# Recommendation tower: tiles 4 and 5 build their one-hots from TensorE distances and one ScalarE pass

## The diff under test

`MEASURED`, the number of tiles whose one-hots come from distances, goes from 4 to 6. With it `DVE_PACKS` is 0 for tiles 4 and 5, steps 2 and 3 run `distances_of` between the parts of their first layers, and the waits of `transposed_sums` and `second_layer` on ScalarE's passes cover these tiles. In step 1 ScalarE also issues three small DMAs that bring the block numbers of tiles 4 and 5 as rows. In step 3 ScalarE now makes packs 2 to 5 of tile 5 ahead of the copy of the transposed sums. The broadcasts of block numbers are loaded for tiles 6 and 7 alone.

```
-MEASURED = 4
+MEASURED = 6
...
                 for q in ahead[0:first]:
                     onehot_pack(t + 2, q)
                 first_units(t, 0)
-                for q in ahead[first:] if t in LATE else ahead[1:2]:
+                for q in ahead[first:] if t + 2 < MEASURED else ahead[1:2]:
                     onehot_pack(t + 2, q)
+                if t == 1:
+                    act.wait_ge(distances_in_psum, 4 * PACKS)
+                    load_block_rows(act, 4)
                 if prepare and t not in LATE:
                     copy_sums(t + 1)
                 first_units(t, 1)
...
-                if t not in LATE:
+                if t + 2 >= MEASURED:
                     for q in ahead[2:]:
                         onehot_pack(t + 2, q)
```

## What the kernel has to compute

```
x = stack([tbl_f[ids[:, f]] for f in range(32)], axis=1)   # 2048 x 32 x 64
s = sum(x, axis=-1)                                        # one number per sample and field
z = s[:, ROW] * s[:, COL]                                  # all 496 pairs of fields
h = concatenate([z, dense_ctx], axis=1)                    # 2048 x 512
h = maximum(h @ W_top1 + b_top1, 0)                        # 512 x 512
h = maximum(h @ W_top2 + b_top2, 0)                        # 512 x 256
y = h @ W_top3                                             # 2048 x 1
```

## Baseline

| | before |
|---|---|
| time, median of 3 runs | 188.55 us (187.46 to 189.26) |
| profiled execution, time | 188.36 us |
| profiled execution, span | 186.6 us |
| mean granted TensorE clock | 0.982 |
| PE busy | 145.9 us (78%) |
| VectorE (DVE) busy | 119.0 us (64%) |
| ScalarE (ACT) busy | 78.4 us (42%) |
| ScalarE on the 12 packs of tiles 4 to 7 that it makes: Square, Relu | 13.7 us, 13.8 us |
| ScalarE's passes over distances, tiles 0 to 3 (24) | 26.7 us |

### One profiled run, no edit

One profiled execution on the slowest core, in us unless ns is written; L12 is line 12 of the kernel. 1 busy time (PEld: TensorE's weight loads), 2 busy tenths in 40 slices (PEclk: granted clock), 3 DMA queues, 4 the chain that ended last, 5 costly groups with the idle time before them and its releaser, 6 DMA issues.

```text
span 186.6 us, 2448 instructions
## 1 busy us (share of the span) xinstructions
PE 145.9 (78%) x888; PEld 107.0 (57%) x888; DVE 119.0 (64%) x229; ACT 78.4 (42%) x106; POOL 109.7 (59%) x112
## 2 busy tenths in 40 slices
PE   0008990378991989966996679999999999999994
PEld 0004330235761856755575556877878787788883
DVE  4997479926568569955599947637736863651301
ACT  2008990030781025830449126638656664324030
POOL 2877777777777778735774077788777875000000
PEclk9999999999999799998799999999999999999999
DMA  6999999569999999833112062421641011000000
GB/s 205 398 210 282 368 390 302 101 189 329 383 294 380 392 333 343 331 139 125 23 32 54 9 226 76 112 74 22 218 123 32 13 26 32 0 0 0 4 0 2
DMA packets 12449, 30.65 MB, mean 164 GB/s; under 512 B 3510, under 2 KB 7638, under 8 KB 10518
## 3 DMA queue, kind: packets, MB, share of 16 engines
q1 hardware_dynamic: 7872, 26.48, 41.4%
q0 software_dynamic: 3456, 3.55, 8.4%
q10 hardware_dynamic: 1110, 0.48, 1.4%
HBM read 30.21 MB, written 0.13 MB: 163 GB/s over the span
## 4 chain that ended last, share of the span: by engine, by line
PE 45%; DMA 29%; DVE 13%; ACT 5%; issue 4%; SPq 2%; ACTq 1%; DVEq 0%
DMA scan_all<-scan_dram 11%; PE ps_h1b L811 11%; PE ps_others L829 9%; PE ps_h1a L811 9%; DMA rows<-in_tbl 9%; DMA scan_dram<-scan_small 4%; ACT onehot L423 4%; PE ps_look L763 4%; PE ps_pairs L750 3%; DMA block_rows<-block_parts 3%; PE ps_pairs L799 3%; DVE scan_onehot L527 2%; PE ps_look L734 2%; DVE onehot L517 2%; DMA number_and_count<-in_ids_slots 2%
## 5 line engine op out<-in xcount | busy, mean ns | idle before, releaser
L406 POOL DMA_INDIRECT gathered<-in_tbl,index x108 | 109.5, 1014 | 47.1 <-issue 32.0
L811 PE MATMUL ps_h1a<-z,W_sb 128*128 128x256 f32 x128 | 33.0, 401 | 1.9 <-DVE z L579 1.1
L829 PE MATMUL ps_others<-W_sb,h 128*128 128x256 f32 x120 | 31.1, 405 | 0.0
L811 PE MATMUL ps_h1b<-z,W_sb 128*128 128x256 f32 x128 | 30.7, 385 | 0.0
L811 PEld LDWEIGHTS ps_h1a<-z,W_sb 128*128 128x128 f32 x128 | 24.3, 198 | 7.9 <-issue 3.9
L811 PEld LDWEIGHTS ps_h1b<-z,W_sb 128*128 128x128 f32 x128 | 23.3, 190 | 4.2 <-issue 1.5
L829 PEld LDWEIGHTS ps_others<-W_sb,h 128*128 128x128 f32 x120 | 23.4, 205 | 3.3
L590 DVE TENSOR_REDUCE scan_sums<-rows 128x33 f32<-128x2112 f32 x9 | 21.0, 2349 | 5.8 <-DMA W_sb<-in_W 3.9
L423 ACT ACTIVATE onehot<-ps_pairs,number_and_count 128x1024 bf16<-128x1024 f32 x12 | 13.4, 1115 | 20.7 <-PE ps_pairs L750 20.1
L538 DVE SCALAR_TENSOR_TENSOR picked<-row_all,number_and_count,ps_look 128x512 bf16<-128x512 uint8 x24 | 17.7, 741 | 6.3 <-PE ps_look L734 6.3
L750 PE MATMUL ps_pairs<-block_rows,distance_sb 3*128 3x256 bf16 x48 | 9.8, 339 | 14.9 <-DMA block_rows<-block_parts 13.7
(11 more groups left out here) (74 smaller groups left out, 149.6 us busy)
## 6 DMA issues: line engine op xcount, KB each, us to landing
rows<-in_tbl SPq DMA_DIRECT2D x9, 1056.0 KB, 19.4
rows<-in_small_tables SPq DMA_DIRECT2D x6, 1152.0 KB, 8.5
block_all<-block_dram SPq DMA_DIRECT2D x4, 768.0 KB, 11.6
scan_all<-scan_dram SPq DMA_DIRECT2D x5, 384.0 KB, 4.0
gathered<-in_tbl,index POOLq DMA_INDIRECT x108, 4.9
row_all<-row_dram SPq DMA_DIRECT2D x8, 192.0 KB
W_sb<-in_W SPq DMA_DIRECT2D x1, 1024.0 KB, 20.0
ones_sb<-in_ones SPq DMA_DIRECT2D x1, 536.0 KB, 14.6
```

Of the source, the lines that this page charges most:

```text
L406: pool.indirect_dma_start(gathered[:, b, n, :], None, tables[GATHERED[f]], bass.IndirectOffsetOnAxis(index[:, t * TILE_CHUNKS + c, f:f + 1 ...
L811: last = pe.matmul(ps_h1[n // 2][:, n % 2 * TB:(n % 2 + 1) * TB], W1_sb[:, k, n * P:(n + 1) * P], z[:, b, k, :], start=(k == 0), stop=(k = ...
L829: last = pe.matmul(out_units, h1[:, k, c * P:(c + 1) * P], W2_sb[:, k, :], start=False, stop=(k == KT - 1))
```

## Measured

The kernel now needs 2.2% more time.

The kernel after takes 192.59 us (median of 4 runs, 191.59 to 193.49) against 188.57 us before (4 runs, 187.46 to 189.26). The ratio is 1.0218 with a 95% interval of 1.0143 to 1.0293: slower by some 4 us. Timed again on another occasion (median of 6 runs) it took 192.51 us against 187.83 us, a ratio of 1.0265 (1.0192 to 1.0338). Executions more than 1.5% above the fastest of their kernel count in the medians and not in the ratios.

A forecast was written before the change was run, and what follows sets the result against it. Waits over DMA and VectorE were taken to bound the kernel up to step 2, nearly gapless TensorE from step 3 on. The sum was 188.55 - 0.8 (step 2) + 5.2 (step 3) = 193.0 us, between 191.0 and 194.8.

The forecast's parts named there:

- That step 3 sets the end and step 2 does not: Up to step 2 waits run over DMA and VectorE; from step 3 TensorE is nearly gapless, so lengthening adds whole.
- Step 2, forecast 0.8 us shorter: VectorE's removed pass, 1.82 us, stands on the path to step 2's transposed sums; 0.8 of 1.8 us counted as won.
- The look-up of the scanned tables: In step 2, delayed by the distances by 3.3 us to about 103.7, still nearly hidden behind VectorE.
- The removed pass in step 1, counted as nothing: VectorE's removed 1.82 us pass in step 1 falls before a wait for a DMA and gives nothing.
- The start of the transposed sums in step 3: Sums wait for the sixth ScalarE pass over their bank, beginning some 11.1 us after the input instead of 5.85.
- The term of step 3, 5.2 us: Step 3's transposed sums begin 5.2 us later: 3 to 3.5 us of matmuls, the rest a stall; nothing behind shortens.
- The way to end not slower that the prediction named: VectorE's whole 1.8 us won, filled TensorE gaps return some 1.4 us of clock, step 3 takes only 3 us: 188.4.

## Review

### Why the prediction was right, and where one term was too small

Step t is the stretch from the start of VectorE's last product of tile t to that of tile t+1; TensorE runs the rest of the first layer of tile t in it.

**The main cause of the measured 192.59 us** (188.57 before) is that tile 5's distances were put into the one step of the loop in which TensorE had no room. Step 3 had 0.3 us of idle time in 14.1 us, and it is 6.66 us longer after the change (14.08 to 20.74): 3.2 us of distance matmuls and the gaps around them, 1.83 us in which TensorE waits for ScalarE's sixth pass over the PSUM bank that the transposed sums of tile 4 need, and 1.62 us because TensorE's clock is low behind that wait in the profiled execution. With only tile 4 changed, step 3 stayed at 14.08 us and the kernel took 187.86 us beside 187.25 before, ratio 1.0039 (0.9989 to 1.0089): no loss. With the sums moved behind the next eight matmuls, so that TensorE works while the pass runs, step 3 fell to 17.56 us and the kernel to 190.47 us, beside 192.51 for the kernel after and 187.83 before. An earlier timing of the same reordering, apart from the kernel after, gave 192.13 us and no gain; step 3 was 17.56 us in both.

**That step 3 sets the end and step 2 does not** was right. TensorE is nearly gapless from step 3 on, and the stretch behind step 3 took 58.94 us before and 59.04 after: the loss is passed on whole.

**Step 2, forecast 0.8 us shorter**, is 0.87 us shorter (20.44 to 19.57). The look-up of the scanned tables, behind the added matmuls, was to move from 6.64 to 9.96 us after the first layer's input and stay nearly hidden. It came at 9.96 (101.47 - 91.51), and of the 1.8 us of VectorE's removed pass a wait for that look-up took 0.77 back:

```profile
102.40 1.14 DVE L554 SCALAR_TENSOR_TENSOR scan_picked<-scan_all,number_and_count,ps_look 99x512 bf16<-99x512 f16 x2 [0.77 <-PE ps_look L766]
```

With only tile 4 changed, VectorE keeps its pass in step 2, and the step takes 20.43 us: so the removed pass is what makes it shorter.

**The removed pass in step 1, counted as nothing**: nothing is seen of it. Step 1 varies from 20.5 to 25.8 us between profiles, and the kernel before took 23.84 us for it in one profile and 20.57 in a second, so a gain or loss of some tenths could not be told. The 2.92 us by which step 1 was shorter in the first pair of profiles are within that spread.

**The start of the transposed sums in step 3, forecast 11.1 us after the first layer's input**, came at 10.89. The figure was taken from step 1, which already had such distances between the parts of its first layer. The pass was forecast to end 1.8 us behind the last distance matmul, and the wait is 1.83 us.

**The term of step 3, 5.2 us, was mis-sized: it is 6.66.** It was counted up to the start of the transposed sums, as matmuls and a stall; there it measures 5.04. Missing are the 1.62 us behind them. The prediction put a changed clock only on the side of a gain, as gaps that would be filled, and did not ask what its own forecast of a stall of 1.8 us would do to the matmuls behind it. The profile before had a row for it: in step 1 eight matmuls took 3.29 us for 1.89 at a granted clock of 0.56, behind a wait of 2.18 us and one of 0.88. With ScalarE's passes over tile 5's distances cut to a quarter of their columns the wait was 0.62 us, and with the sums moved behind there was none; in both the clock stayed up with all the distance matmuls in place, so the added matmuls do not lower it. The wait is what went with the low clock in step 3, but a wait does not fix it: in step 2 of the kernel before, behind equal waits of 1.77, 1.47 and 0.83 us, the clock was full in one profile and 0.55 in the other, and two of ten executions of the kernel after (191.59 and 191.74 us) show no low clock at all. So the 1.62 us are the price in the profiled executions and not in all.

**Why 192.6 and not 188.55 - 0.87 + 6.66 = 194.3**: the kernel before loses time to a low clock in some of its own executions, in one profile at the end of step 1, in the other in step 2 (22.04 us for 20.44). In all six profiles of kernels with both tiles changed step 2 took 19.57 or 19.58 us; the added matmuls fill TensorE's idle time there, which may be why. That gives back up to 2.5 us in an execution that had the low clock in step 2. The times bear this out in part. Of the executions whose clock is on record, 5 of 30 of the kernel before have a mean granted clock of 1.00 (185.49 to 186.88 us, mean 186.3), and 2 of 10 of the kernel after (191.59 and 191.74). These are 5.4 us apart where the medians are 4.0 and 4.7 apart, which fits a low clock that costs the kernel before somewhat more than the kernel after. Of the 5.4 us the steps place 5.04 - 0.87 = 4.2; the rest, with step 1's spread, stays open. That the prediction's sum, 193.0, comes within 0.4 us of the time is in part luck: it left out 1.62 us in step 3 and what the low clock costs the kernel before, and the two work against each other.

**The way to end not slower that the prediction named**, 188.4 us, needed VectorE's whole 1.8 us won, step 3 to pay only 3 us and the clock to give back 1.4. What holds of it is that the matmuls fill gaps in step 2. Step 3 pays near 3 us only with the sums moved behind the next eight matmuls (3.5 us), where there is neither stall nor low clock, and that kernel still takes 190.47 us.

The wait itself is needed as long as the sums share the distances' bank. The Trainium skill, in "PSUM — Partial Sum Buffer", section "PSUM bank collisions raise a hardware error", tells to guard PSUM by semaphores by bank and 32-partition quadrant, or simply by bank, and not by address. No run here leaves that guard out: they move the wait or shorten it.

### What to carry to other kernels

Work moved off one engine is priced in the step in which it lands: 24 matmuls were free in a step where TensorE idled for 4.5 us and cost over 3 us in one where it idled for 0.3. When the moved work borrows a buffer that the busy engine needs next, look for the last pass that holds it, and put other work of that engine between; one reordering took 3.2 us off step 3 here and, timed beside the kernel after, gave back 2.0 of 4.7 us. A forecast stall on TensorE should be priced together with the matmuls behind it: in the profiled execution 1.83 us of waiting were followed by another 1.62 of low clock. Stages of two single profiles are compared safely only where they repeat: 2.9 us of difference in step 1 were within what one program shows between executions.

### What the runs showed of the hardware

TensorE's clock fell behind a wait of 1.83 us in step 3, with 0.61 and 0.56 granted in the stretches behind it in two profiles, and did not behind one of 0.62 or 0.88 us with ScalarE's passes cut short. It came back within the next matmuls: the second layer behind the pair factors took 1.89 us again. At the end of step 1 the eight matmuls of the second layer were at full clock behind waits for VectorE of 0.50 to 1.63 us in four profiles and at the lower one behind 1.77 to 3.41 us in five. The wait alone does not fix it: at the end of step 2 the same waits, 1.47 and 0.83 us, stood ahead of 1.89 us for these matmuls in one profile of the kernel before and of 3.30 us in the other. What else decides is not shown by these runs. Away from DMAs the program repeats very closely: step 3 came out at 14.07 to 14.08 us in three profiles and at 17.56 in both of another kernel, while step 1 spread over 5.3 us.
